# A float32 two-layer adapter kernel by Strassen-like products: another order of the last three products, T2 and T3 made elsewhere, and a reordered x stage

## The chip, the cores and the metric

The kernel runs on the 8 cores of one Trainium2 chip. Each core computes one of the 8 batch entries; the cores do not talk to each other. The metric is the device time in microseconds (us) of the slowest core; lower is better. Engines: TensorE (PE; PEld for its weight loads), VectorE (DVE), ScalarE (ACT), GpSimd (POOL), and SyncE (SP), which only issues transfers. A queue named after an engine (SPq, POOLq) holds the transfers that it issues.

## What is computed

For each batch entry, x is 512 tokens by 2048:

```
B_req = B[adapter_ids]; A_req = A[adapter_ids]          # layer 0, rank 16
x = x + einsum(einsum(x, B_req), A_req)
base  = einsum('bsi,oi->bso', x, weight) + bias          # layer 1, 2048 x 2048
low   = einsum('bsi,bri->bsr', x, a_sel)                 # rank 16
x = x + base + scale * einsum('bsr,bor->bso', low, b_sel)
```

All values are float32. The bulk of the work is the product of x (after layer 0) with the 2048 x 2048 weight. The kernel adds the identity to the weight's diagonal blocks, which gives the "x +" of layer 1.

## The kernel before

**Numbers in two parts.** Each operand is split into a part rounded to fp32r (`hi`, made by ScalarE: "rounding") and the remainder (`lo`, made by VectorE: "rest"). A product is three matmuls: hi x hi, lo x hi, hi x lo.

**Seven products.** The 2 x 2 block product of weight blocks B11, B12, B21, B22 and x blocks A11 to A22 is done with seven block products instead of eight, in the order of line 36: P1, P2, Q5, Q3, N6, N7, N4. Q5's weights are T1 = B11 + B12', N6's are T2 = T1 + B22, N4's add B21 to it, and N7's are T3 = B12' + B22 (B12' is the chunk with output half 1 and input half 0). T1, T2 and N4's weights are made in `sums` by accumulating transfers of POOL (L745), T3 in a raw slot by VectorE (`sum_t3`, L562). Each product is 8 steps; a step is a chunk of 512 KB, 24 matmuls of 256 columns. Two steps fill a pair of output tiles, for some products with a rank-16 product behind (`rank_side`, L828).

**Buffers.** `sums` holds 8 chunks, `w_raw` has 6 slots for raw chunks, and the split weights `w_hi`, `w_lo` have 5 slots. So ScalarE rounds step n once TensorE has finished step n - 5 (`w_used`), VectorE makes the rest of step n (`w_ready`), and TensorE starts it. A raw slot is loaded again (`slot_free`, L273) when its step's rest is done or, for T3's second chunk, when the sum is made. Products use the PSUM banks `first` or `second`; evictions (`save_...`) run on ScalarE for P1 and P2 and on VectorE for the rest, about six steps behind the splitting.

**x stage.** SP loads x in 16 chunks of 256 KB; POOL loads `ids`, computes row numbers and gathers the layers' small matrices: `ba0_raw`, `a1_raw`, and `p1_up` with both layers' up rows. From the first two come `down` (`round_down`, L317, and its rest, L467), which TensorE needs for the z products (`z_part`, L781, L782), 32 matmuls of 512 columns, with `c_parts` (L789) after chunk 9. Behind z, z's rounding and rest, and `up`'s rounding (L338) and rests (L498), TensorE makes 16 corrections (L796); VectorE adds them to x (`add_x1`, L516), and the sum's first half of columns is split for P1 (`round_x1`, `rest_x1`). The first three corrections stand ahead of P1, the others between its matmuls. Only 64 rows of `up`, layer 0's, carry data for the corrections; the others are for the rank products. TensorE begins the kernel with 7 warm-up matmuls (L835).

The order on each engine is that of the code; engines meet only through semaphores.

## Time and profile before

| | before |
|---|---|
| median of 3 runs | 225.27 us (224.03 to 225.99) |
| the profiled execution's own time | 224.69 us |
| span of its slowest core, 7 | 222.7 us (all cores 218.8 to 222.7) |
| PE busy | 191.6 us (86%) |
| DVE busy | 151.1 us (68%) |
| ACT busy | 94.0 us (42%) |
| POOL busy | 35.3 us (16%) |
| moved by DMA | 43.62 MB |

The span runs from the first to the last instruction of a core. Busy shares are means over stages with different limits. The granted clock is the share of 2.4 GHz at which TensorE runs; 0.50 is 1.2 GHz. Lines are those of the kernel before.

### The profile page before, as it was taken

To read this page: it belongs to the slowest core of one execution; us is meant where nothing else is said; L and a number is where in the kernel's file an instruction comes from. 1 tells how busy PE (TensorE), PEld (TensorE's weight loads), DVE (VectorE), ACT (ScalarE), POOL (GpSimd) and SP (SyncE) were. 2 spreads that over 40 slices of the span, in tenths; PEclk is the share of its full clock that TensorE was granted. 3 is DMA by queue.
4 is the path that set the end of the run, shared out by engine and by line. 5 is a ranking of instruction groups with operands and counts; after the bars stand their busy time and mean duration, and the time that the engine had idled before them with its cause. 6 is when DMAs were issued, how large, how long until landed. Compare 5 with 4: busy or idle time off the path is not lost.

```text
span 222.7 us, 3501 instructions; the slowest of 8 cores (218.8 to 222.7 us)
## 1 busy us (share of the span) xinstructions
PE 191.6 (86%) x1456; PEld 183.9 (83%) x1456; DVE 151.1 (68%) x182; ACT 94.0 (42%) x116; POOL 35.3 (16%) x49
## 2 busy tenths in 40 slices
...
GB/s 148 259 342 260 370 333 322 302 160 156 148 190 183 221 244 278 223 172 235 217 299 196 120 178 149 146 180 160 268 312 151 249 224 52 96 85 61 50 47 47
DMA packets 14031, 43.62 MB, mean 196 GB/s; under 512 B 1760, under 2 KB 2784, under 8 KB 13888
## 3 DMA queue, kind: packets, MB, share of 16 engines
...
q14 instruction: 4, 0.03, 0.0%
...
## 4 chain that ended last, share of the span: by engine, by line
PE 67%; DMA 16%; DVE 9%; ACT 3%; issue 2%; SPq 0%; POOL 0%; DVEq 0%; ACTq 0%; POOLq 0%
PE bank L816 20%; PE bank L820 20%; PE bank L818 20%; DMA w_raw<-w_t 10%; DMA ba_raw<-ba_in,rows 4%; DVE w_lo L552 3%; PE bank L828 2%; DMA ids<-ids_in 2%; PE bank L796 2%; DVE w_raw L562 2%; PE bank L781 2%; PE bank L782 1%; DVE up L498 1%; DVE x_raw L516 1%; ACT up L338 1%
## 5 line engine op out<-in xcount | busy, mean ns | idle before, releaser
L816 PE MATMUL bank<-xs_hi,w_hi 128*128 128x256 f32 x448 | 128.9, 288 | 7.1 <-DVE w_lo L552 6.9
L820 PE MATMUL bank<-xs_hi,w_lo 128*128 128x256 f32 x448 | 128.1, 286 | 0.0
L818 PE MATMUL bank<-xs_lo,w_hi 128*128 128x256 f32 x448 | 128.1, 286 | 0.0
L816 PEld LDWEIGHTS bank<-xs_hi,w_hi 128*128 128x128 f32 x448 | 87.2, 195 | 9.0 <-DVE w_lo L552 9.0
L818 PEld LDWEIGHTS bank<-xs_lo,w_hi 128*128 128x128 f32 x448 | 87.4, 195 | 0.6
L820 PEld LDWEIGHTS bank<-xs_hi,w_lo 128*128 128x128 f32 x448 | 87.3, 195 | 0.0
L398 ACT CAST w_hi<-sums 128x1024 fp32r<-128x1024 f32 x32 | 33.2, 1048 | 39.6 <-PE bank L820 31.9
L552 DVE TENSOR_TENSOR w_lo<-sums,w_hi 128x1024 fp32r<-128x1024 f32 x32 | 38.8, 1222 | 14.2 <-ACT w_hi L398 14.2
L398 ACT CAST w_hi<-w_raw 128x1024 fp32r<-128x1024 f32 x24 | 24.9, 1046 | 41.5 <-DVE w_raw L562 15.7
L745 POOL DMA_DIRECT2D sums<-w_t x24 | 21.2, 883 | 104.4 <-DVE w_lo L552 104.3
L552 DVE TENSOR_TENSOR w_lo<-w_raw,w_hi 128x1024 fp32r<-128x1024 f32 x24 | 29.1, 1221 | 8.8 <-ACT w_hi L398 8.7
L781 PE MATMUL bank<-xs_hi,w_hi 128*128 128x512 f32 x16 | 8.2, 510 | 13.1 <-DVE w_hi L467 12.3
L562 DVE TENSOR_TENSOR w_raw<-w_raw 128x1024 f32<-128x1024 f32 x8 | 9.8, 1222 | 13.6 <-DMA w_raw<-w_t 13.6
L460 DVE TENSOR_TENSOR xs_lo<-x_raw,xs_hi 128x512 fp32r<-128x512 f32 x16 | 10.7, 688 | 10.1 <-ACT xs_hi L311 10.0
L781 PEld LDWEIGHTS bank<-xs_hi,w_hi 128*128 128x128 f32 x16 | 3.8, 235 | 16.3 <-DVE w_hi L467 13.0
L365 ACT ACTIVATE xs_hi<-x_raw 128x1024 fp32r<-128x1024 f32 x12 | 12.7, 1056 | 7.9 <-DVE x_raw L516 4.9
L533 DVE TENSOR_TENSOR xs_lo<-x_raw,xs_hi 128x1024 fp32r<-128x1024 f32 x10 | 12.2, 1220 | 1.6 <-ACT xs_hi L365 1.6
L516 DVE TENSOR_TENSOR x_raw<-bank,x_raw 128x512 f32<-128x512 f32 x16 | 10.8, 686 | 2.9 <-PE bank L796 2.9
L796 PE MATMUL bank<-z_rows,up 128*128 128x512 f32 x16 | 7.4, 488 | 5.8 <-DVE up L498 5.8
L311 ACT CAST xs_hi<-x_raw 128x512 fp32r<-128x512 f32 x16 | 9.5, 616 | 5.5 <-DMA x_raw<-x_t 5.1
L621 DVE SCALAR_TENSOR_TENSOR p_up<-p_up,bias_sb,bank 128x256 f32<-128x256 f32 x8 | 3.5, 476 | 10.7 <-PE bank L828 10.7
L796 PEld LDWEIGHTS bank<-z_rows,up 128*128 128x128 f32 x16 | 3.7, 241 | 6.3 <-DVE up L498 6.2
...
## 6 DMA issues: line engine op xcount, KB each, us to landing
...
x_raw<-x_t SPq DMA_DIRECT2D x16, 256.0 KB, 7.9
...
out_t<-v_out POOLq DMA_DIRECT2D x8, 256.0 KB, 6.8
out_t<-q_out POOLq DMA_DIRECT2D x4, 256.0 KB, 2.6
out_t<-p_up SPq DMA_DIRECT2D x4, 256.0 KB, 2.2
ids<-ids_in POOLq DMA_DIRECT2D x1, 4.5 KB, 4.3
```

Of the source, the lines that this page charges most:

```text
L365: nc.scalar.mul(xs(xs_hi, j)[:, at], x_operand[j][:, at], -1.0 if j == N4 else 1.0).then_inc(xop_rounded, 1)
L398: nc.scalar.copy(w_hi[:, n % W_SPLIT], operand(n)).then_inc(w_rounded, 1)
L516: nc.vector.tensor_tensor(x_raw[:, k], correction_banks[k % CORRECTIONS][:], x_raw[:, k], ALU.add).then_inc(x1_added, 1)
L533: nc.vector.tensor_tensor(xs(xs_lo, j)[:, at], x_operand[j][:, at], xs(xs_hi, j)[:, at].bitcast(F32), ALU.subtract).then_inc(xop_ready, 1)
L552: nc.vector.tensor_tensor(w_lo[:, n % W_SPLIT], operand(n), w_hi[:, n % W_SPLIT].bitcast(F32), ALU.subtract).then_inc(w_ready, 1)
L562: nc.vector.tensor_tensor(raw(t3_b12_use(i)), raw(t3_b12_use(i)), raw(t3_b22_use(i)), ALU.add).then_inc(t3_summed, 1)
L745: pool.dma_start(sums[:, i], w_t[c], accum_op=ALU.add).then_inc(t_landed[i], 16)
L781: nc.tensor.matmul(z_bank[:], down[:, k], xs_hi[:, k % KH], start=k == 0, stop=False)
L796: nc.tensor.matmul(correction_banks[k % CORRECTIONS][:], up[:, k * P:(k + 1) * P], z_rows[:], start=True, stop=True).then_inc(correction_d ...
L816: nc.tensor.matmul(to, w_hi[:, slot, kk, at], x_hi, start=begins, stop=False, skip_group_check=True)
L818: nc.tensor.matmul(to, w_hi[:, slot, kk, at], x_lo, start=False, stop=False, skip_group_check=True)
L820: last = nc.tensor.matmul(to, w_lo[:, slot, kk, at], x_hi, start=False, stop=False, skip_group_check=True)
```

## The change

The last products come in the order N6, N4, N7. N4 uses the banks `second`. T2 is summed by VectorE from `sums` and the raw B22 chunk, behind Q3's rests, in place of POOL's eight accumulating transfers and four diagonals. T3 is made in `sums`: its first chunk is loaded there by SP when N4's step is rounded, and VectorE adds B22, which SP has loaded a second time into raw slots. p1_out is finished in two evictions, `save_p` after N4 and `save_out21` after N7; the q_out stores are issued by ACT.

In the x stage SP loads `ids` first and x in ten groups; POOL gathers the up rows of each layer apart (64 rows each), layer 1's after x. `up` is rounded and rested in four pieces of 1024 columns, the first within z, three within P1. Zero matmuls (`keep_warm`) stand ahead of z (56), behind each z part (2) and behind z (12). The corrections read only layer 0's 64 rows. P1's first four steps run in two interleaved pairs, with the corrections between them.

```diff
-P1, P2, Q5, Q3, N6, N7, N4 = range(PRODUCTS)
+P1, P2, Q5, Q3, N6, N4, N7 = range(PRODUCTS)
...
-X_GROUPS = 16 * [1]
+X_GROUPS = (1, 1, 2, 2, 2, 2, 2, 2, 1, 1)
...
+UP_AT = 10
...
-WARM_UP = 7
+WARM_UP = 56
+WARM_Z = 2
+WARM_END = 12
...
         def product_bank(j, n):
-            return (second if j in (Q5, Q3) else first)[n]
...
-            for k in range(KC):
-                sp.dma_start(x_raw[:, k], x_t[:, k]).then_inc(x_landed[k], 16)
+            sp.dma_start(ids[:].rearrange("p a b -> p (a b)"), ids_in).then_inc(ids_landed, 16)
+            for g, size in enumerate(X_GROUPS):
+                k = sum(X_GROUPS[:g])
+                sp.dma_start(x_raw[:, k:k + size], x_t[:, k:k + size]).then_inc(x_landed[g], 16)
...
-                    sp.wait_ge(w_ready, Q3 * STEPS + use - STEPS + 1)
-                elif use % 2 == 0:
-                    sp.wait_ge(w_ready, N7 * STEPS + (use - 2 * STEPS) // 2 + 1)
+                    sp.wait_ge(t2_summed, use - STEPS + 1)
                 else:
-                    sp.wait_ge(t3_summed, (use - 2 * STEPS) // 2 + 1)
+                    sp.wait_ge(t3_summed, use - 2 * STEPS + 1)
...
+            def load_b22_again(i):
+                slot_free(t3_use(i) - W_RAW)
+                load_raw(t3_use(i), chunk(i, 1, 1))
...
+            for i in range(W_RAW):
+                load_b22_again(i)
             for i in range(STEPS):
-                slot_free(t3_b12_use(i) - W_RAW)
-                load_raw(t3_b12_use(i), chunk(i, 1, 0))
-                slot_free(t3_b22_use(i) - W_RAW)
-                load_raw(t3_b22_use(i), chunk(i, 1, 1))
+                sp.wait_ge(w_ready, N4 * STEPS + i + 1)
+                sp.dma_start(sums[:, i], w_t[chunk(i, 1, 0)]).then_inc(t3_landed[i], 16)
+            for i in range(W_RAW, STEPS):
+                load_b22_again(i)
...
-                        act.wait_ge(t_landed[i], 32)
+                    act.wait_ge(t2_summed, i + 1)
...
-                    act.wait_ge(t_landed[i], 48)
+                    act.wait_ge(t_landed[i], 32)
...
+                act.wait_ge(up_ready, 4)
...
+            for n in range(HP):
+                t = KC // 2 + PAIR * n
+                act.wait_ge(out22_saved, n + 1)
+                act.dma_start(out_t[:, t:t + PAIR, HT:TOK], q_out[:, n]).then_inc(out22_stored, 16)
...
+            def sum_t2(i):
+                nc.vector.tensor_tensor(sums[:, i], sums[:, i], raw(b22_use(i)), ALU.add).then_inc(t2_summed, 1)
 
             def sum_t3(i):
-                raw_wait(dve, t3_b12_use(i))
-                raw_wait(dve, t3_b22_use(i))
-                nc.vector.tensor_tensor(raw(t3_b12_use(i)), raw(t3_b12_use(i)), raw(t3_b22_use(i)), ALU.add
-                                        ).then_inc(t3_summed, 1)
+                dve.wait_ge(t3_landed[i], 16)
+                raw_wait(dve, t3_use(i))
+                nc.vector.tensor_tensor(sums[:, i], sums[:, i], raw(t3_use(i)), ALU.add).then_inc(t3_summed, 1)
...
-                    add_diagonal(raw(t3_b12_use(i)), i, t3_diag)
+                    add_diagonal(sums[:, i], i, t3_diag)
...
+            def save_p(n):
+                dve.wait_ge(n4_done, n + 1)
...
+                dve.wait_ge(w_used, N7 * STEPS + 2 * n + 2)
+                dve.wait_ge(p_saved, PAIR * (n + 1))
+                at = p1_out[:, n].rearrange("p h t -> p (h t)")
+                nc.vector.tensor_tensor(at, at, first[n][:], ALU.subtract).then_inc(out21_saved, 1)
...
                     rest_c()
-            rest_up(0)
-            rest_up(1)
+                if k == UP_AT:
+                    rest_up(0, 0)
...
-                if N7 * STEPS <= n + T3_AHEAD < N4 * STEPS:
+                if j == Q3:
+                    sum_t2(i)
+                if N7 * STEPS <= n + T3_AHEAD < ALL_STEPS:
                     sum_t3(n + T3_AHEAD - N7 * STEPS)
...
+            nc.gpsimd.tensor_tensor(rows[0:HALF, 1, 3:4], rows[HALF:P, 0, 2:3], ids[HALF:P, 2, 2:3], ALU.add
+                                    ).then_inc(rows_ready, 1)
+            pool.wait_ge(rows_ready, 2)
...
+            gather(ba0_raw[:].rearrange("p l k r -> p (l k r)"), ba0_in, slice(0, P), 0, ba0_landed)
+            gather(a1_raw[:].rearrange("p k r -> p (k r)"), a1_in, slice(0, P), 1, a1_landed)
+            gather(p1_up[0:HALF], up_in, slice(0, HALF), 2, up_landed[0])
+            pool.wait_ge(x_landed[-1], 16)
+            gather(p1_up[HALF:P], up_in, slice(0, HALF), 3, up_landed[1])
...
-            store11(0)
-            for i in range(STEPS):
-                add_to_sums(i, Q5 * STEPS + i, chunk(i, 1, 1))
-                if i % 2 == 0 and i < 6:
-                    store11(i // 2 + 1)
+            for n in range(HP):
+                store11(n)
...
-                    begins = j in (P1, Q5, N6) and k == 0 and h == 0
+                    begins = j in (P1, Q5, N6, N4) and k == 0 and h == 0
...
+            def keep_warm(count):
+                for n in range(count):
+                    nc.tensor.matmul(second[3][:, 0:HT], z_neg[:, 0:P], z_neg[:], start=True, stop=True)
+
+            pe.wait_ge(z_neg_cleared, 1)
+            keep_warm(WARM_UP)
             pe.wait_ge(cleared, 2)
-            for n in range(WARM_UP):
...
             for k in range(KC):
                 z_part(k)
+                keep_warm(WARM_Z)
                 if k == C_AT:
                     c_parts()
-
-            pe.wait_ge(up_ready, 2)
+            keep_warm(WARM_END)
+
+            pe.wait_ge(up_ready, 1)
             pe.wait_ge(z0_ready, 1)
-            pe.wait_ge(c_ready, 1)
...
-            for n in range(STEPS):
+            for n in (0, 2):
                 pe.wait_ge(w_ready, n + 1)
                 for kk in range(KQ):
-                    pe.wait_ge(xop_ready, P1_ORDER[n] % 2 * KQ + kk + 1)
+                    k = n // 2 * KQ + kk
+                    pe.wait_ge(xop_ready, k + 1)
                     step_k(n, kk)
...
+                    if kk == 0:
+                        pe.wait_ge(w_ready, n + 2)
+                    step_k(n + 1, kk)
+                    correction(CORRECTIONS + k + n // 2)
+                    if k == KQ - 1:
+                        pe.wait_ge(up_ready, 2)
+                        correction(CORRECTIONS + KQ)
+                        cross_term()
+            for n in range(4, STEPS):
+                pe.wait_ge(w_ready, n + 1)
+                for kk in range(KQ):
+                    step_k(n, kk)
+                    if CORRECTIONS + 1 + (n - 2) * KQ + kk < KC:
+                        correction(CORRECTIONS + 1 + (n - 2) * KQ + kk)
+
+            pe.wait_ge(up_ready, 4)
...
+                        if j == N4:
+                            pe.wait_ge(v_saved, PAIR * (i // 2 + 1))
                         if j == N7:
                             pe.wait_ge(out12_saved, i // 2 + 1)
-                        if j == N4:
-                            pe.wait_ge(out22_saved, i // 2 + 1)
```

TensorE, behind the last z part and into P1. Before (z products L781/L782, corrections L796, a step's matmuls L816, L818, L820):

```order
L782 MATMUL bank<-xs_lo,w_hi 128x512
L796 MATMUL bank<-z_rows,up 128x512 x3
L816 MATMUL bank<-xs_hi,w_hi 128x256
L818 MATMUL bank<-xs_lo,w_hi 128x256
L820 MATMUL bank<-xs_hi,w_lo 128x256
L816 MATMUL bank<-xs_hi,w_hi 128x256
L818 MATMUL bank<-xs_lo,w_hi 128x256
L820 MATMUL bank<-xs_hi,w_lo 128x256
L796 MATMUL bank<-z_rows,up 128x512
```

In the changed kernel (z products L801/L802, zero matmuls L855, corrections L816, a step's matmuls L836 on):

```order
L802 MATMUL bank<-xs_lo,w_hi 128x512
L855 MATMUL bank<-z_neg 128x256 x14
L816 MATMUL bank<-z_rows,up 128x512 x3
L836 MATMUL bank<-xs_hi,w_hi 128x256
L838 MATMUL bank<-xs_lo,w_hi 128x256
L840 MATMUL bank<-xs_hi,w_lo 128x256
L836 MATMUL bank<-xs_hi,w_hi 128x256
L838 MATMUL bank<-xs_lo,w_hi 128x256
L840 MATMUL bank<-xs_hi,w_lo 128x256
```

Fourteen zero matmuls now lie between the last z product and the corrections.

VectorE, from the first addition to x into P1's weights. Before (L516 addition to x, L521 rest of x, L552 rest of w, L539 diagonal):

```order
L516 TENSOR_TENSOR x_raw<-bank,x_raw 128x512 x2
L521 TENSOR_TENSOR xs_lo<-x_raw,xs_hi 128x256
L552 TENSOR_TENSOR w_lo<-sums,w_hi 128x1024
L516 TENSOR_TENSOR x_raw<-bank,x_raw 128x512
L521 TENSOR_TENSOR xs_lo<-x_raw,xs_hi 128x256
L539 TENSOR_TENSOR sums<-sums,ident 128x2x128
L516 TENSOR_TENSOR x_raw<-bank,x_raw 128x512
L521 TENSOR_TENSOR xs_lo<-x_raw,xs_hi 128x256
L516 TENSOR_TENSOR x_raw<-bank,x_raw 128x512
L521 TENSOR_TENSOR xs_lo<-x_raw,xs_hi 128x256
L552 TENSOR_TENSOR w_lo<-sums,w_hi 128x1024
```

In the changed kernel (L533 addition, L538 rest of x, L569 rest of w, L515 half a rest of `up`):

```order
L533 TENSOR_TENSOR x_raw<-bank,x_raw 128x512
L569 TENSOR_TENSOR w_lo<-sums,w_hi 128x1024
L533 TENSOR_TENSOR x_raw<-bank,x_raw 128x512
L538 TENSOR_TENSOR xs_lo<-x_raw,xs_hi 128x256
L569 TENSOR_TENSOR w_lo<-sums,w_hi 128x1024
L538 TENSOR_TENSOR xs_lo<-x_raw,xs_hi 128x256
L533 TENSOR_TENSOR x_raw<-bank,x_raw 128x512
L538 TENSOR_TENSOR xs_lo<-x_raw,xs_hi 128x256
L533 TENSOR_TENSOR x_raw<-bank,x_raw 128x512
L538 TENSOR_TENSOR xs_lo<-x_raw,xs_hi 128x256
L533 TENSOR_TENSOR x_raw<-bank,x_raw 128x512 x2
L515 SCALAR_TENSOR_TENSOR up<-p_up,up 16x1024
```

The second chunk's rest of w moved ahead of the second rest of x, and a piece of `up` stands among the x operations.

VectorE, in the middle of the last product but one and its T3 sums. Before (L562 T3 sum in a raw slot, L552 rest, L609 eviction of N6), in N7:

```order
L552 TENSOR_TENSOR w_lo<-w_raw,w_hi 128x1024
L562 TENSOR_TENSOR w_raw<-w_raw 128x1024
L552 TENSOR_TENSOR w_lo<-w_raw,w_hi 128x1024
L562 TENSOR_TENSOR w_raw<-w_raw 128x1024
L609 TENSOR_TENSOR v_out<-bank,v_out 128x512
L552 TENSOR_TENSOR w_lo<-w_raw,w_hi 128x1024
L562 TENSOR_TENSOR w_raw<-w_raw 128x1024
L539 TENSOR_TENSOR w_raw<-w_raw,ident 128x2x128
```

In the changed kernel (L578 T3 sum in `sums`, L569 rest, L630 `save_p`, L556 diagonal), in N7:

```order
L569 TENSOR_TENSOR w_lo<-sums,w_hi 128x1024
L578 TENSOR_TENSOR sums<-sums,w_raw 128x1024
L556 TENSOR_TENSOR sums<-sums,ident 128x2x128
L630 SCALAR_TENSOR_TENSOR p_up<-p_up,bias_sb,bank 128x256 x2
L569 TENSOR_TENSOR w_lo<-sums,w_hi 128x1024
L578 TENSOR_TENSOR sums<-sums,w_raw 128x1024
L569 TENSOR_TENSOR w_lo<-sums,w_hi 128x1024
L578 TENSOR_TENSOR sums<-sums,w_raw 128x1024
```

The sums now read `sums` and a raw slot, and the rests read `sums`.

## Rows read from the trace of the kernel before

**Rows 1.** Cores: the longest span, with its mean granted clock.

```profile
core 7: 222.7 us, clock 0.969
```

**Rows 2.** Chain of waits, core 7: start us, us, what (xN: so many instructions).

```profile
75.10 0.23 PE bank L828 x2
81.08 0.23 PE bank L828 x2
141.61 0.47 PE bank L828 x4
156.40 9.66 DMA w_raw<-w_t
218.92 0.25 PE bank L828 x2
```

**Rows 3.** Timeline of ScalarE, core 7, T3: start, us, line, op, [idle before <- releaser].

```profile
167.42 1.06 ACT L398 CAST w_hi<-w_raw 128x1024 fp32r<-128x1024 f32 x1 [6.91 <-DVE w_raw L562]
```

**Rows 4.** Timeline of TensorE, core 7 first, then core 1, in N7.

```profile
184.13 0.39 PE L816 MATMUL bank<-xs_hi,w_hi 128*128 128x256 f32 x1 [3.20 <-DVE w_lo L552]
181.29 0.38 PE L816 MATMUL bank<-xs_hi,w_hi 128*128 128x256 f32 x1 [1.56 <-DVE w_lo L552]
```

**Rows 5.** Windows, core 7: us, PE, PEld, DVE, ACT, POOL busy, PEclk, DMA share, GB/s.

```profile
186.00:187.00 1.00, 1.00 (x6) 1.00 (x6) 0.96 (x3) 0.05 (x1) 0.00 (x0) 0.50 0.00 0
35.00:36.00 1.00, 0.00 (x0) 0.00 (x0) 0.97 (x2) 0.00 (x0) 0.00 (x0) 0.56 1.00 321
36.30:45.00 8.70, 6.70 (x24) 5.69 (x25) 6.67 (x13) 4.02 (x7) 0.99 (x1) 0.50 0.98 311
```

**Rows 6.** Timeline at the start: POOL, ACT, PE of core 7, then core 4.

```profile
6.83 1.06 POOL L738 DMA_INDIRECT ba_raw<-ba_in,rows  x1 [0.29 <-POOL rows L730]
15.19 0.83 ACT L317 CAST w_hi<-ba_raw 128x768 fp32r<-128x768 f32 x1 [4.17 <-DMA ba_raw<-ba_in,rows]
17.27 0.80 PE L781 MATMUL bank<-xs_hi,w_hi 128*128 128x512 f32 x1 [12.30 <-DVE w_hi L467]
...
7.84 1.06 POOL L738 DMA_INDIRECT ba_raw<-ba_in,rows  x1 [0.29 <-POOL rows L730]
15.49 0.83 ACT L317 CAST w_hi<-ba_raw 128x768 fp32r<-128x768 f32 x1 [3.07 <-DMA ba_raw<-ba_in,rows]
```

**Rows 7.** Chain of waits, core 7, at the start.

```profile
1.32 4.35 DMA ids<-ids_in
21.05 0.43 PE bank L781
21.76 0.23 PE bank L781
...
24.05 1.71 PE bank L789 x16
```

**Rows 8.** Timeline behind z: ACT, DVE, PE of core 7, then PE of core 0.

```profile
30.75 0.58 ACT L342 CAST z_rows<-bank 64x512 fp32r<-64x512 f32 x1
30.76 4.71 DVE L498 SCALAR_TENSOR_TENSOR up<-p_up,up 16x2048 fp32r<-16x2048 f32 x2 [1.03 <-ACT up L338]
39.90 0.58 PE L816 MATMUL bank<-xs_hi,w_hi 128*128 128x256 f32 x1 [2.00 <-DVE w_lo L552]
...
40.61 0.58 PE L816 MATMUL bank<-xs_hi,w_hi 128*128 128x256 f32 x1 [2.00 <-DVE w_lo L552]
```

**Rows 9.** Timeline of VectorE, core 7, in P1 and P2.

```profile
56.61 1.29 DVE L516 TENSOR_TENSOR x_raw<-bank,x_raw 128x512 f32<-128x512 f32 x2
...
67.20 2.38 DVE L552 TENSOR_TENSOR w_lo<-w_raw,w_hi 128x1024 fp32r<-128x1024 f32 x2
```

**Rows 10.** Timeline of VectorE, core 7: Q3's first rest.

```profile
106.20 1.23 DVE L552 TENSOR_TENSOR w_lo<-w_raw,w_hi 128x1024 fp32r<-128x1024 f32 x1 [1.31 <-ACT w_hi L398]
```

**Rows 11.** Timeline of VectorE, core 7: the last eviction.

```profile
219.19 0.87 DVE L621 SCALAR_TENSOR_TENSOR p_up<-p_up,bias_sb,bank 128x256 f32<-128x256 f32 x2 [5.11 <-PE bank L828]
```

**Rows 12.** DMA issues on the page: KB each, us to landing.

```profile
out_t<-p_up SPq DMA_DIRECT2D x4, 256.0 KB, 2.2
```

More of the change, by code:

```diff
@@ L128, in product_bank @@
         def product_bank(j, n):
-            return (second if j in (Q5, Q3) else first)[n]
+            return (second if j in (Q5, Q3, N4) else first)[n]
         ids_landed = sem("ids_landed")
@@ L141, in two_adapter_layers @@
         a1_landed = sem("a1_landed")
-        up_landed = sem("up_landed")
-        x_landed = [sem(f"x_landed{k}") for k in range(KC)]
+        up_landed = [sem(f"up_landed{n}") for n in range(2)]
+        x_landed = [sem(f"x_landed{g}") for g in range(len(X_GROUPS))]
         b11_landed = [sem(f"b11_landed{i}") for i in range(STEPS)]
@@ L176, in two_adapter_layers @@
         t_landed = [sem(f"t_landed{i}") for i in range(STEPS)]
-        t2_diag = sem("t2_diag")
+        t2_summed = sem("t2_summed")
+        t3_landed = [sem(f"t3_landed{i}") for i in range(STEPS)]
         t3_summed = sem("t3_summed")
@@ L220, in raw_wait @@
             engine.wait_ge(w_landed[use % W_RAW], 16 * (use // W_RAW + 1))
+        x_group = [g for g, size in enumerate(X_GROUPS) for _ in range(size)]
         def step_of(i):
@@ L233, in operand @@
                 return raw(b22_use(i))
-            if j == N7:
-                return raw(t3_b12_use(i))
             return sums[:, i]
@@ L438, in _ @@
             round_w(4)
+            round_up(1, 0)
+            round_up(1, 1)
             act.wait_ge(bias_landed, 16)
@@ L609, in save_out12 @@
                 nc.vector.tensor_tensor(at, first[n][:], at, ALU.add).then_inc(out12_saved, 1)
+            def save_p(n):
+                dve.wait_ge(n4_done, n + 1)
+                for h in range(PAIR):
+                    t = PAIR * n + h
+                    nc.vector.scalar_tensor_tensor(
+                        out=p1_out[:, n, h], in0=p1_out[:, n, h], scalar=bias_sb[:, t:t + 1],
+                        in1=second[n][:, h * HT:(h + 1) * HT], op0=ALU.add, op1=ALU.subtract).then_inc(p_saved, 1)
             def save_out22(n):
```

126 lines of the change are left out of this document (47 added, 79 removed).

## The prediction

> **What bounds the kernel now.** I read the cores first, then the chain of waits, then the timeline of each engine, then the windows with TensorE's clock. The profiled execution took 224.69 us and its slowest core spans 222.7 us [rows 1], so 2.0 us lie around the span. The sum is made against this execution; the median of the runs shown, 225.27 us, is 0.6 us longer.
>
> TensorE is the bound. A pair of steps (24 matmuls each) with its rank product costs 81.08 - 75.10 = 5.98 us [rows 2]: 0.12 us for a matmul of 256 columns, 2.88 us for a step. P2 begins at 75.10 + 0.23 - 5.98 = 69.35 us, and the last matmul ends at 218.92 + 0.25 = 219.2 us. Two stretches fall out of the beat.
>
> The first is N7. Q3 ends at 141.61 + 0.47 = 142.1 us [rows 2]. N6 and N7 are 16 steps, 46.1 us, N4 is four pairs, 24.0 us; without a stall the end would be 212.1 us, so 7.05 us are lost. The place is T3. Its two chunks share six raw slots, and a slot is loaded anew only when the step that held it is done with. One load takes 9.66 us [rows 2]; ScalarE stands 6.91 us for the sum behind such a load [rows 3]. TensorE then stands 3.20 us on core 7, and on core 1 1.56 us [rows 4]. A little behind core 7's gap the granted clock is 0.50, which is 1.2 GHz [rows 5].
>
> The second is the start. TensorE waits 12.30 us for the parts of `down`, that is for a gather issued at 6.83 us, rounded from 15.19 us on [rows 6]. Ahead of the gather, `ids` takes 4.35 us among the x loads. The first z products run at 1.2 GHz (0.43 us), the later ones at 2.4 GHz (0.23 us) [rows 7]. z ends at about 30.5 us, a quarter us ahead of its rounding; then the rests of `up` hold VectorE for 4.71 us. P1 starts at 39.90 us [rows 8]. The granted clock falls at 35 to 36 us and is 0.50 up to 45 us [rows 5].
>
> **The change part by part.** *T3.* B22 is loaded a second time into the raw slots, early. T3's other chunk goes straight into `sums`, each load issued when N4's step of that number is rounded; the sum is made six steps later. That leaves 6 x 2.88 = 17.3 us for a load that takes up to 9.66 us [rows 2]. The last two B22 loads also have five steps. I take all of it: **-7.05**; bounds 0 (as late as now) and -7.05. VectorE's share lies beside TensorE: from N4's step 6 to N7's step 5 it has 16 operations of 1.14 us, 4 diagonals of about 0.4 (the size of half an x addition) and 4 save_p of 0.87 [rows 9, 11], 23.3 us in eight steps of 23.0, on top of a lead (next part). So 0.
>
> *T2 on VectorE.* Eight accumulating DMAs and four diagonals go, eight additions of a rest's size come. Two rests take 2.38 us, a new one every 1.14 us [rows 9]. VectorE ends Q3's first rest at 107.4 us [rows 10]; TensorE starts Q3 at 117.2 us: a lead of 9.8 us. Where a diagonal stands ahead of a step, ScalarE waits for VectorE and VectorE then for ScalarE, so additions come in series there. Adding them row by row I get N6's first rest 5 us later than now, 6.6 us ahead of TensorE. So 0; without the lead it would be 8 x 1.14 = 9 us.
>
> *Order of the last products.* TensorE's work is the same and each bank waits for an older eviction: 0. Behind the last matmul stand two additions of 512 columns (1.29 us for two [rows 9]) instead of two halves (0.87 us [rows 11]): **+0.4**. The q_out stores go through ACT's queue, where nothing is left.
>
> *Start, the gather.* `ids` is now SP's first transfer. A lone 256 KB store takes 2.2 us to land [rows 12], `ids` took 4.35 [rows 7]; it is also issued half a us earlier, and POOL gains one small operation. The gather is then issued near 4.3 us, 2.5 us earlier. If it takes as long as now, it lands 2.5 us earlier. Core 4 issues it 1.01 us later than core 7 and has it only 0.30 us later [rows 6]: by this the shift is 0.8 us. If it also passes the x loads that are not yet issued, it is 4.5 us. I take **-2.5**, by the row's own duration. By the Trainium skill, "DMA: Bandwidth & Descriptors", Queues, rings and completion order, each engine takes turns between the queues that it has work for; by this rule too x's backlog would not count and the whole 2.5 us would come, but 8.4 us for 256 KB do not look like a fair turn.
>
> *Start, the z stretch.* Warm-up is 56 matmuls of 256 columns from 1.2 us on: at 0.21 us for the first 4 us, then at 0.12, it ends near 9.7 us. z starts near 14.8 us. The clock now falls 5 us behind z's end [rows 5, 8], so I expect z to begin at 1.2 GHz again, for 4.2 us as now (17.27 to 21.05 + 0.43 us [rows 6, 7]). A part then costs 2 x 0.43 + 2 x 0.21 = 1.28 us, later 2 x 0.23 + 2 x 0.12 = 0.70. Ten parts and c's 1.71 us take 10.6 us, now 25.76 - 17.27 = 8.5: **+2.1**. With the clock up from the start it is +0.45. What follows c is paced by ScalarE and VectorE and stays. The Trainium skill, "TensorE: Matmul & The Clock Gate", The HAM clock gate, calls the slow level the default which activity releases; by this the zero products help only where no idle time lies ahead of them.
>
> *Start, behind z.* Half of a rest of `up` is now inside z and three halves move into P1. Left are z's rounding (0.58 us [rows 8]) and rest, 1.35 us in all, a diagonal (0.35), one addition (0.6), a rest of w (1.14), another addition (0.6) [rows 9], a rest of 256 columns (0.4; it and the diagonal are estimated as half an addition): P1 starts 4.45 us behind z's end instead of 39.90 - 30.5 = 9.4: **-4.95**.
>
> *P1.* It takes 69.35 - 39.90 = 29.4 us now, the half clock included. TensorE's work at 2.4 GHz is 8 x 2.88 + 14 x 0.23 = 26.3 us. But it now wants w's steps 1 and 2, then 3 and 4, in pairs, and VectorE has more to do. Its new order, in us behind P1's start, by [rows 8, 9]: step 2's rest 1.15, two x rests and additions to 4.35, an addition to 4.95, the next (which waits for a correction) to 6.15, a half rest of `up` 7.35, two x rests 8.05, step 3's rest 9.2. TensorE is ready for step 3 at 7.85. Two additions 10.4, two x rests 11.2; step 4's rounding on ScalarE comes only behind the last x rounding and takes to 11.9, the rest to 13.1; TensorE is ready at 9.95. Step 7's rest comes at 26.5, behind two more half rests (TensorE ready at 25.7), step 8's at 30.4 (ready at 29.4), since ScalarE's save_p1 waits for `up_ready` ahead of it. P1 ends at 33.3: **+3.9**. Bounds: -3.1 (no waits) and +6 (the 3.2 us wait brings the low clock back, as in [rows 4]).
>
> Sum: -7.05 + 0.4 - 2.5 + 2.1 - 4.95 + 3.9 = -8.1. When N7 no longer waits, the core that starts last sets the time, as core 0, whose P1 starts at 40.61, 0.7 us behind core 7's [rows 8]: **+0.7**. 224.69 - 7.4 = 217.3 us.
>
> **Rivals.**
> 1. *The clock stays up.* The gather lands so early that warm-up and z nearly meet, and P1's waits are short. z then costs 0.45 instead of 2.1, the gather gives up to 2 us more: 217.3 - 1.65 - 2 = 213.7 us. For it: the gap of 1.56 us on core 1 was borne [rows 4]. Against it: 4.5 of P1's 7 us of waits stand in one cluster.
> 2. *The start gives nothing.* The gather shifts by 0.8 us and P1 takes the +6: 217.3 + 1.7 + 2.1 = 221.1 us. For it: VectorE has nearly no free time in P1.
> 3. *T3 comes late again, and the kernel is slower.* The loads into `sums` cannot go before N4's rounding. Past 17.3 us each us of a load's time goes to TensorE. To eat the gain of 7.4 and 1% more (2.3), a load must take 27 us; the time is then 227 us. Against it: 9.66 us in the fuller stage of today, with 16 loads where 10 will be.
> 4. *The zero products hold no clock* and only lengthen z. That is the +2.1, already in the likeliest case.
>
> **How the numbers follow.** Likeliest, 215.5 to 219 us: 0.50. Rival 1, 213 to 215.5: 0.22. Rival 2, 219 to 223: 0.20. Within 1%, 223 to 227.5 (about what a measurement of this kernel can tell from no change): 0.05, with T3 half cured. Slower: 0.03, rival 3. The range of 213.0 to 221.5 leaves out the tails of the first two rivals and all of the last two cases, together under 0.2.
>
> **What would show it.** T3: no gap of TensorE from P2 to the end, last matmul 142.8 us behind P2's start. T2: N6's first rest 6 to 7 us ahead of TensorE. Gather: issued near 4.3, rounded from 12.7 us on. z: the first product 0.43 us apart from the next, the end near 30 us. P1: starts 4.5 us behind z, waits of 1.35 and 3.15 us ahead of steps 3 and 4, 33 us long. Wrong would be: a wait for loads of `sums` in N7, ScalarE standing in z for the gather of `up`, or a P1 under 30 us.

## The result and the profile after

The changed kernel takes 228.77 us (median of 4 runs, 228.59 to 229.2); the kernel before, run beside it, 225.63 us. The ratio is 1.0152, 95% interval 1.0111 to 1.0194: slower by 1.5%. The forecast was 217.3 us, range 213.0 to 221.5. The profiled execution took 228.66 us. Some executions of every kernel here are slower as a whole, with the cores of one die at a lower granted clock; the ratios leave them out.

The cores of the kernel after: the longest and the shortest span, with the mean granted clock.

```profile
core 4: 226.9 us, clock 0.947
core 1: 224.9 us, clock 0.954
```

The cores lie within 2 us (before, 218.8 to 222.7 us), so no single core explains the loss. I go through core 4 in order of time.

The start, timeline of core 4, to be held against [rows 6]:

```profile
2.85 0.19 POOL L753 TENSOR_TENSOR rows<-ids 128x3 int32<-128x3 int32 x1 [0.89 <-DMA ids<-ids_in]
3.88 1.18 POOL L762 DMA_INDIRECT ba_raw<-ba_in,rows  x1 [0.31 <-POOL rows L758]
6.66 0.90 POOL L762 DMA_INDIRECT p_up<-up_in,rows  x1 [0.30 <-issue]
14.06 0.83 ACT L325 CAST w_hi<-ba_raw 128x768 fp32r<-128x768 f32 x1 [1.93 <-DMA ba_raw<-ba_in,rows]
16.16 0.83 ACT L325 CAST w_hi<-a_raw 128x768 fp32r<-128x768 f32 x1 [1.26 <-DMA a_raw<-a_in,rows]
17.55 0.77 PE L801 MATMUL bank<-xs_hi,w_hi 128*128 128x512 f32 x1 [7.75 <-issue]
18.12 0.63 PE L802 MATMUL bank<-xs_lo,w_hi 128*128 128x512 f32 x1
18.55 0.63 PE L855 MATMUL bank<-z_neg 128*128 128x256 f32 x2
```

The gather is issued at 3.88 us instead of 6.8 to 7.8, but `down`'s parts are rounded from 14.06 and 16.16 us: on this core the second part, `a1`, now comes 2.1 us behind the first, and z starts at 17.55 us. Over the 8 cores z's first product comes at 16.92 us in the mean, before at 17.29.

From z's first product to z's rounding it takes 15.75 us in the mean, before 13.66; from there to P1 4.99, before 9.15. P1 starts 2.4 us earlier (37.66 and 40.09). Then it takes 40.2 to 41.6 us, before 28.9 to 29.5. TensorE's gap ahead of P1 and the gaps in it, timeline of core 4 after:

```profile
38.29 0.36 PE L836 MATMUL bank<-xs_hi,w_hi 128*128 128x256 f32 x1 [2.48 <-DVE xs_lo L538]
51.39 0.39 PE L836 MATMUL bank<-xs_hi,w_hi 128*128 128x256 f32 x1 [0.88 <-DVE w_lo L569]
55.23 0.58 PE L836 MATMUL bank<-xs_hi,w_hi 128*128 128x256 f32 x1 [2.86 <-DVE w_lo L569]
76.71 0.39 PE L836 MATMUL bank<-xs_hi,w_hi 128*128 128x256 f32 x1 [0.88 <-DVE w_lo L569]
```

The windows of core 4, TensorE alone (us, length, PE busy and matmuls, PEclk, DMA share, GB/s):

```profile
36.00:39.00 3.00, 0.71 (x6) 1.00 1.04 382
39.00:45.00 6.00, 5.96 (x23) 0.50 1.04 309
45.00:53.00 8.00, 6.49 (x35) 0.93 0.76 216
53.00:59.00 6.00, 3.77 (x14) 0.50 0.88 140
59.00:80.00 21.00, 20.12 (x137) 0.99 0.54 90
80.00:222.00 142.00, 142.00 (x1188) 1.00 0.54 156
```

In P1 the granted clock is 0.50 twice, from 39 and from 53 us: right behind the gap ahead of P1 and in the wait of 2.86 us. Before, it is low once in P1, up to 45 us [rows 5]. The last row is the products half: from 80 to 222 us TensorE never stands still.

A third thing is in no gap. The timeline of TensorE around one correction, core 4 after, at 2.4 GHz; PEld rows are weight loads, of which some are left out:

```profile
59.70 0.28 PE L838 MATMUL bank<-xs_lo,w_hi 128*128 128x256 f32 x1
59.82 0.28 PE L840 MATMUL bank<-xs_hi,w_lo 128*128 128x256 f32 x1
60.03 0.18 PEld L816 LDWEIGHTS bank<-z_rows,up 64*128 64x128 f32 x1
60.03 0.50 PE L816 MATMUL bank<-z_rows,up 64*128 64x512 f32 x1
60.46 0.19 PEld L836 LDWEIGHTS bank<-xs_hi,w_hi 128*128 128x128 f32 x1 [0.25 <-issue]
60.46 0.39 PE L836 MATMUL bank<-xs_hi,w_hi 128*128 128x256 f32 x1
60.69 0.28 PE L838 MATMUL bank<-xs_lo,w_hi 128*128 128x256 f32 x1
```

The same place of the kernel before, core 7:

```profile
51.75 0.28 PE L820 MATMUL bank<-xs_hi,w_lo 128*128 128x256 f32 x1
51.75 0.19 PEld L796 LDWEIGHTS bank<-z_rows,up 128*128 128x128 f32 x1
51.87 0.39 PE L796 MATMUL bank<-z_rows,up 128*128 128x512 f32 x1
52.10 0.28 PE L816 MATMUL bank<-xs_hi,w_hi 128*128 128x256 f32 x1
52.22 0.27 PE L818 MATMUL bank<-xs_lo,w_hi 128*128 128x256 f32 x1
```

Read the starts. Before, from the last product ahead of the correction to the second behind it: 0.47 us. After: 60.69 - 59.82 = 0.87 us.
### The profile page after: what moved, and what is told of

It reads as the page before. It is cut to its first block, busy times and chain, and to the rows that moved or that the text cites. A ratio compares the mean times of both kernels' runs of the same rounds, so it can differ in the third digit from the quotient of the medians.

```text
span 226.9 us, 3692 instructions; the slowest of 8 cores (224.9 to 226.9 us)
## 1 busy us (share of the span) xinstructions
PE 206.5 (91%) x1549; PEld 196.7 (87%) x1549; DVE 162.3 (72%) x193; ACT 96.3 (42%) x119; POOL 25.5 (11%) x38
## 4 chain that ended last, share of the span: by engine, by line
PE 70%; DVE 4%; DVEq 1%; ACT 0%; issue 0%
PE bank L836 23%; PE bank L838 22%; PE bank L840 22%; PE bank L848 2%; DVE w_lo L569 2%; PE bank L816 1%; DVE up L515 1%; DVE x_raw L533 1%; DVE xs_lo L550 1%; DVEq L80 1%; ACT xs_hi L375 0%; DVE q_out L638 0%
## 5 line engine op out<-in xcount | busy, mean ns | idle before, releaser
L836 PE MATMUL bank<-xs_hi,w_hi 128*128 128x256 f32 x448 | 130.2, 291 | 7.1 <-DVE w_lo L569 4.6
L836 PEld LDWEIGHTS bank<-xs_hi,w_hi 128*128 128x128 f32 x448 | 87.3, 195 | 11.8 <-issue 6.1
L405 ACT CAST w_hi<-sums 128x1024 fp32r<-128x1024 f32 x40 | 41.7, 1047 | 52.7 <-PE bank L840 48.0
L569 DVE TENSOR_TENSOR w_lo<-sums,w_hi 128x1024 fp32r<-128x1024 f32 x40 | 48.7, 1222 | 16.7 <-ACT w_hi L405 16.3
L775 POOL DMA_DIRECT2D sums<-w_t x16 | 13.9, 866 | 94.3 <-DVE w_lo L569 94.3
L405 ACT CAST w_hi<-w_raw 128x1024 fp32r<-128x1024 f32 x16 | 16.5, 1045 | 18.7 <-DVE w_raw L556 11.8
L569 DVE TENSOR_TENSOR w_lo<-w_raw,w_hi 128x1024 fp32r<-128x1024 f32 x16 | 19.3, 1222 | 4.7 <-ACT w_hi L405 4.7
L855 PEld LDWEIGHTS bank<-z_neg 128*128 128x128 f32 x100 | 16.7, 223 | 3.0 <-DVE z_neg L646 1.2
L476 DVE TENSOR_TENSOR xs_lo<-x_raw,xs_hi 128x512 fp32r<-128x512 f32 x16 | 10.6, 687 | 12.0 <-ACT xs_hi L319 11.9
L855 PE MATMUL bank<-z_neg 128*128 128x256 f32 x100 | 17.1, 313 | 1.2 <-DVE z_neg L646 1.2
L533 DVE TENSOR_TENSOR x_raw<-bank,x_raw 128x512 f32<-128x512 f32 x16 | 10.9, 687 | 9.6 <-PE bank L816 9.5
L801 PE MATMUL bank<-xs_hi,w_hi 128*128 128x512 f32 x16 | 7.8, 486 | 7.8 <-issue 7.8
L375 ACT ACTIVATE xs_hi<-x_raw 128x1024 fp32r<-128x1024 f32 x12 | 12.7, 1056 | 3.9 <-DVE x_raw L590 3.0
L801 PEld LDWEIGHTS bank<-xs_hi,w_hi 128*128 128x128 f32 x16 | 3.5, 221 | 8.5 <-issue 7.9
L573 DVE TENSOR_TENSOR sums<-sums,w_raw 128x1024 f32<-128x1024 f32 x8 | 9.8, 1220 | 0.0
L578 DVE TENSOR_TENSOR sums<-sums,w_raw 128x1024 f32<-128x1024 f32 x8 | 9.7, 1218 | 0.0
## 6 DMA issues: line engine op xcount, KB each, us to landing
x_raw<-x_t SPq DMA_DIRECT2D x6, 512.0 KB, 14.8
```

The source lines that it names most:

```text
L375: nc.scalar.mul(xs(xs_hi, j)[:, at], x_operand[j][:, at], -1.0 if j == N4 else 1.0).then_inc(xop_rounded, 1)
L405: nc.scalar.copy(w_hi[:, n % W_SPLIT], operand(n)).then_inc(w_rounded, 1)
L476: nc.vector.tensor_tensor(xs_lo[:, k % KH], x_raw[:, k], xs_hi[:, k % KH].bitcast(F32), ALU.subtract).then_inc(x_ready, 1)
L533: nc.vector.tensor_tensor(x_raw[:, k], correction_banks[k % CORRECTIONS][:], x_raw[:, k], ALU.add).then_inc(x1_added, 1)
L569: nc.vector.tensor_tensor(w_lo[:, n % W_SPLIT], operand(n), w_hi[:, n % W_SPLIT].bitcast(F32), ALU.subtract).then_inc(w_ready, 1)
L775: pool.dma_start(sums[:, i], w_t[c], accum_op=ALU.add).then_inc(t_landed[i], 16)
```

## The experiments

Ratios are to the kernel before, run beside each. Stretches are read from the profiled execution; a mean is over its 8 cores.

**1. The products half alone.** The kernel before with the new order of products, T2, T3, evictions and stores, the x stage untouched:

```diff
-P1, P2, Q5, Q3, N6, N7, N4 = range(PRODUCTS)
+P1, P2, Q5, Q3, N6, N4, N7 = range(PRODUCTS)
... (with sum_t2, sum_t3 into `sums`, save_p, the stores on ACT)
```

> Before with the products' half of the change alone (order N6, N4, N7; T2 on VectorE; T3 in sums; stores on ACT), x stage as before. Theory T (T3's loads were the stall, nothing new stalls): N7's 7.05 us go, the tail costs 0.4, so 225.3 - 6.6 + 0.7 (latest starter) = 219.4 us, ratio 0.974, no gap of TensorE behind P2. Rival (T2's additions or the new order cost what T3 gives): 225 us or more.

219.65 us, 0.9692 (0.9645 to 0.9739). P1 takes 29.25 us and the last matmul comes 142.6 us behind P2's start. This half does what the prediction says: about -7 us.

**2. The x stage alone.** The complement.

> The other half of the change alone: the x stage as changed (`ids`, x loads, rows of each layer, pairs of steps, zero matmuls), the last products as before. If the two halves add up: ratio 1.0152 / 0.969 = 1.047, P1 41 us long, and TensorE's gaps in N7 as before. By the prediction's terms for the x stage (-2.5 + 2.1 - 4.95 + 3.9 = -1.45 us): ratio 0.994.

234.57 us, 1.0402 (1.0324 to 1.048); the product with experiment 1 is 1.008, and with the two intervals 0.996 to 1.021, which holds the whole change's 1.0152. P1 takes 40.98 us. So the loss is all in the x stage.

**3. The 64-row form in the kernel before.**

```diff
-  correction_banks[k % CORRECTIONS][:], up[:, k * P:(k + 1) * P], z_rows[:],
+  correction_banks[k % CORRECTIONS][:], up[0:HALF, k * P:(k + 1) * P], z_rows[0:HALF],
```

> Before with one line changed: the 16 corrections read 64 rows of up and z_rows instead of 128. Theory A (a 64-row matmul among 128-row ones costs TensorE some 0.4 us more each at 2.4 GHz, since its weight load no longer hides behind the matmul ahead): +5 to +8 us, 231 us. Rival B (P1's length in the changed kernel comes from VectorE's order and the pairing alone): no change, 225.5 us.

233.71 us, 1.0301 (1.0235 to 1.0367). One line costs 3%. P1 takes 34.7 to 36.9 us instead of 29.2. In P1 stand 13 of the 16 corrections, and 13 x 0.40 is 5.2 us; the stretch grew by 7.1 in the mean. At 1.2 GHz one costs 0.59 more (1.44 us from the last product ahead to the second behind it, instead of 0.85), and more of P1 runs at 1.2 GHz. The windows of TensorE, core 7 of this run:

```profile
42.00:53.00 11.00, 11.00 (x38) 0.50 0.73 166
53.00:70.00 17.00, 17.00 (x103) 0.96 0.70 105
```

The clock is low to past 53 us here, before up to 45 [rows 5].

**4. The form with the clock held.** To part the two, the same line in a kernel of experiment 10 (the products half, `ids` first, 92 zero matmuls ahead of z and 50 behind it), where zero matmuls bridge much of the idle time.

> The kernel with the products half, `ids` first and 92 and 50 zero matmuls (P1 27.8 us where the clock holds), with the corrections on 64 rows. Theory A (each correction among the products costs 0.40 us more in this form): P1 27.8 + 13 x 0.40 = 33.0 us long, with the clock at 2.4 GHz; ratio 0.975 to 0.982. Rival (the form costs by keeping the clock low, as when it came back only at 51 to 56 us in the kernel before with 64 rows): P1 28 to 29.5 us long where the clock is up, ratio 0.954 to 0.962.

222.3 us, 0.9853 (0.9815 to 0.9891). The windows of TensorE, core 5 and then core 3:

```profile
36.00:48.00 12.00, 11.75 (x72) 1.00 1.03 300
48.00:66.00 18.00, 18.00 (x124) 1.00 0.91 167
...
36.00:48.00 12.00, 12.00 (x41) 0.50 1.01 297
48.00:66.00 18.00, 18.00 (x114) 0.99 0.77 131
```

On core 5, alone of the eight, the clock stays up through P1, which takes 31.2 us, 3.5 more than the 27.8 with 128 rows (there five cores keep it in P1): that is the form alone. It is less than the 5.2 expected. The 27.8 hold 1.5 us of small waits beside TensorE's 26.3, and the sum fits if the longer corrections fill these: 26.3 + 13 x 0.40 = 31.5. On core 3 the clock is low to past 47 us and P1 takes 36.7 us. The form costs both ways. Why the clock stays low longer with it is not settled.

**5. The changed kernel with 128 rows.** Rows 64 to 127 of `up` are zeroed at the start; layer 1's pieces are made only behind the corrections that read them:

```diff
+                if layer == 1:
+                    act.wait_ge(correction_done, KC // 2 * (half + 1))
...
+            nc.gpsimd.memset(up[HALF:P].bitcast(F32), 0.0).then_inc(up_cleared, 1)
... (with the corrections on `up` and `z_rows` whole, and the fourth piece of `up` moved to step 8)
```

> After with the corrections reading 128 rows again. up's rows 64 to 127 are zeroed first (GpSimd), so layer 1's two pieces are rounded only when the corrections that read them are done. Theory A: 16 corrections give back 0.4 us each and the additions of x wait less, P1 36 us instead of 41.6, in all -5 to -8 us, 222 us. Rival B: within 1 us of 228.8.

227.54 us, 1.0046 (1.0018 to 1.0073): faster than the change, by 1% and not by the 2 to 3% expected. P1 takes 38.7 to 39.9 us. The repair brought its own wait; TensorE's gaps in P1, core 6 of this run:

```profile
49.27 0.39 PE L841 MATMUL bank<-xs_hi,w_hi 128*128 128x256 f32 x1 [1.07 <-DVE w_lo L573]
53.11 0.48 PE L841 MATMUL bank<-xs_hi,w_hi 128*128 128x256 f32 x1 [2.86 <-DVE w_lo L573]
73.81 0.58 PE L841 MATMUL bank<-xs_hi,w_hi 128*128 128x256 f32 x1 [2.92 <-DVE w_lo L573]
```

The third row, 0.88 us in the changed kernel, is now 2.92: the piece of `up` that I moved there holds step 8's rest back. The low clock at P1's start is shorter, too: on this core, and much the same on the others, it is back up at 43.0 us, 4.6 behind P1's start; in the changed kernel on core 4, and much the same on five others, at 45.9, 7.6 behind it. This repair is not clean; the next is cleaner.

**6. 128 rows and all of `up` ahead of P1, the paired order kept.**

```diff
-                if k == UP_AT:
-                    round_up(0, 0)
+            for n in range(4):
+                round_up(n // 2, n % 2)
             round_z0()
... (the rests alike; corrections on 128 rows; layer 1's gather behind x's fourth load)
```

> The changed kernel, but all four pieces of `up` are prepared ahead of z's rounding, as the kernel before does with its two, and the corrections read all 128 rows again; steps 0 to 3 stay interleaved in pairs. Theory U (the form of the corrections and the pieces of `up` inside P1 make P1 long, the pairs do not): P1 starts 3 to 4.5 us later than in the changed kernel, is 29 to 32 us long instead of 41.4, ratio to the kernel before 0.975 to 0.99. Theory O (the paired order of steps 0 to 3 is what P1 pays for, by waits for step 3 and 4's rests and the low clock behind them): P1 stays 34 to 37 us long with a gap of 2 us or more, ratio 1.00 to 1.01.

226.23 us, 1.0077 (1.0041 to 1.0113). P1 takes 34.5 us in the mean, 6.7 less than after, 5.3 more than in experiment 1, which has before's order. Both theories hold a part. What is given back stands ahead of P1, which starts at 41.61 us instead of 37.66. The gaps of core 1:

```profile
52.42 0.38 PE L830 MATMUL bank<-xs_hi,w_hi 128*128 128x256 f32 x1 [1.32 <-DVE w_lo L566]
56.27 0.58 PE L830 MATMUL bank<-xs_hi,w_hi 128*128 128x256 f32 x1 [2.87 <-DVE w_lo L566]
```

These are the two waits that the prediction worked out at 1.35 and 3.15 us. They belong to the paired order.

**7. What the long wait does to the clock.** A first try put 24 zero matmuls behind the first four steps, and 45 instead of 12 behind z, 18 more ahead of P1:

> The changed kernel with more zero matmuls: 45 instead of 12 behind z, 18 between the first corrections and P1, 24 ahead of step 4, where TensorE waits 2.9 us. Theory L (each of the two waits brings back the low clock, which costs 2.5 to 3 us behind it): granted clock at 2.4 GHz through P1, P1 35 to 37 us long instead of 41.2, ratio 0.988 to 0.996. Rival (the low clock costs little, the waits and the 64-row form make up the whole): P1 39.5 to 42 us long, ratio 1.008 to 1.02.

232.92 us, 1.0347 (1.0279 to 1.0414), a miss by my own placing: the wait of 2.9 us stands ahead of the fourth step, inside the pair, and the 24 came behind it; the others moved P1 from 37.7 to 41.2 us. It still shows one thing: with the clock at 1.00 from P1's start to that wait, P1 took 42.0 us in the mean with 2.8 us of zero matmuls in it (24 x 0.117), so 39.2 without. P1's first two steps took 10.3 us on every core, in the changed kernel 12.7 in the mean and 13.1 on core 4: that is what the low clock at P1's start costs, 2.4 and 2.8 us. (Behind the wait the clock stayed low a little longer, which took some of it back.) The second try put them in the right place and nowhere else:

```diff
                     if kk == 0:
+                        if n == 2:
+                            fill(24)
                         pe.wait_ge(w_ready, n + 2)
... (with the definition of `fill`)
```

> The changed kernel with one addition: 24 zero matmuls right ahead of the wait of 2.86 us for the rest of P1's fourth step, where the granted clock falls. Theory L (the wait brings back the low clock, and that costs 2 to 3 us behind it): the clock stays at 2.4 GHz behind that wait, P1 38.5 to 39.5 us long instead of 41.2, ratio 1.002 to 1.008. Rival (the low clock there costs nothing, since VectorE's next rests are late anyway): P1 40.8 to 42 us long, ratio 1.012 to 1.018.

226.41 us, 1.0046 (1.0013 to 1.0079). P1 takes 38.8 us in the mean instead of 41.2. The windows of core 4:

```profile
39.00:45.00 6.00, 6.00 (x21) 0.50 1.04 305
51.00:55.00 4.00, 3.97 (x31) 1.00 0.65 105
55.00:61.00 6.00, 6.00 (x39) 1.00 0.72 119
```

The wait is as long as before, but TensorE is not idle in it, and the clock stays up. From the third step's start to P1's end it takes 26.5 us instead of 28.5; the other 0.4 us lie ahead of the wait, where four cores of this run, against two, had a shorter low clock. So the wait of 2.86 us costs 2.0 us once more behind it. This is the mechanism of the prediction's upper bound for P1 ("+6"), which it held less likely.

**8. The zero matmuls in z.** The changed kernel with `WARM_Z = 0` and `WARM_END = 0`.

> The changed kernel without the zero matmuls between z's products and behind z (the 56 of the warm-up stay). Theory Z (they only lengthen z): z's end 1.5 to 3 us earlier, P1 length unchanged near 41.4, ratio 1.002 to 1.008. Rival (they keep the clock up to P1, or z's end is set by ScalarE and VectorE): same z end or a longer stretch at 1.2 GHz in P1, ratio 1.012 to 1.025.

225.72 us, 1.004 (1.0012 to 1.0068). z's first product to its rounding takes 13.46 us instead of 15.75, and P1 is as long as in the changed kernel within 0.6 us. The 56 ahead of z stayed. Behind an idle time of 7.75 us the others only lengthen z.

**9. The gather.** First the x loads: the changed kernel with 16 single loads.

```diff
-X_GROUPS = (1, 1, 2, 2, 2, 2, 2, 2, 1, 1)
+X_GROUPS = 16 * (1,)
```

> After with x loaded in 16 transfers of 256 KB as before, instead of ten, six of them 512 KB. Theory G (x's longer packets take the engines from the gathers of ba and a, which land at 14.1 and 16.2 us although issued 3 us earlier): both land 1.5 to 2.5 us earlier, z and P1 begin as much earlier, 227 us. Rival H (the gathers land when most of x has, whatever its packets): no change, 228.8 us.

227.72 us, 1.0056 (1.0017 to 1.0095); z's first product at 16.13 us in the mean, 0.8 earlier (the cores lie between 15.0 and 17.9, in the changed kernel between 16.1 and 17.6, so this is rough). Then `ids` alone, on top of experiment 1:

```diff
+            sp.dma_start(ids[:].rearrange("p a b -> p (a b)"), ids_in).then_inc(ids_landed, 16)
             for k in range(KC):
...
-            pool.dma_start(ids[:].rearrange("p a b -> p (a b)"), ids_in).then_inc(ids_landed, 16)
```

> The kernel before with the products half of the change (0.969), plus `ids` as SP's first transfer, all else in the x stage as before. By the prediction's term for the gather (-2.5 us): ratio 0.958. Theory Q (the gather lands when x's backlog lets it, nearly whenever it is issued): gather issued near 3.8 us, first product of z 0 to 1 us earlier than before (16 to 17.5 us), ratio 0.964 to 0.969.

216.27 us, 0.963 (0.9572 to 0.9689). Timeline of core 7:

```profile
3.62 1.18 POOL L744 DMA_INDIRECT ba_raw<-ba_in,rows  x1 [0.31 <-POOL rows L736]
12.45 0.83 ACT L318 CAST w_hi<-ba_raw 128x768 fp32r<-128x768 f32 x1 [1.06 <-DMA ba_raw<-ba_in,rows]
13.18 0.83 ACT L318 CAST w_hi<-a_raw 128x768 fp32r<-128x768 f32 x1
14.52 0.79 PE L777 MATMUL bank<-xs_hi,w_hi 128*128 128x512 f32 x1 [9.61 <-DVE w_hi L469]
```

z starts at 14.39 us in the mean, 2.9 earlier than before: Theory Q falls, and the prediction's -2.5 us is right for this edit alone. (The rule of the Trainium skill that the prediction named, "DMA: Bandwidth & Descriptors", Queues, rings and completion order, that each engine takes turns between its queues, agrees with these rows.) Something else in the new x stage takes it back. I suspected the gather of `up`, which no longer waits for an x tile:

```diff
-                if n == 2:
-                    pool.wait_ge(x_landed[5], 16)
```

> The kernel with the products half and `ids` first (0.963; first product of z at 14.0 to 14.9 us), but POOL no longer waits for the sixth x tile ahead of the gather of `up`, which thus follows the two gathers of `down` at once, as in the changed kernel. Theory G3 (the gather of `up` shares the queue with a1's and holds z back): first product of z at 15.5 to 17.5 us, ratio 0.967 to 0.975. Rival X (only the form of the x loads held the changed kernel's z back): first product of z stays at 14.0 to 15.0 us, ratio 0.960 to 0.966.

216.67 us, 0.9617 (0.9555 to 0.9679), first product at 14.2 to 14.9 us: an early gather of 128 rows does no harm. But the changed kernel's early gather has 64 rows:

```diff
-X_GROUPS = (1, 1, 2, 2, 2, 2, 2, 2, 1, 1)
+X_GROUPS = 16 * (1,)
...
+            pool.wait_ge(x_landed[5], 16)
             gather(p1_up[0:HALF], up_in, slice(0, HALF), 2, up_landed[0])
```

> The changed kernel with 16 single x loads (first product of z at 15.0 to 17.9 us), and its first gather of `up`, of 64 rows, held until the sixth x tile is there, as before. Theory G64 (the gather of 64 rows right behind those of `down` holds the last of them back): parts of `down` rounded from 12.2 and 13.0 us, first product at 14.0 to 15.0 us, 1 to 2 us earlier. Rival (something else in the new x stage holds it): first product stays at 15.0 to 17.9 us.

226.27 us, 1.0043 (1.0013 to 1.0073). First product at 14.4 to 14.8 us on all cores; run with 16 loads and the early gather, 15.0 to 17.9. Timeline of core 7:

```profile
11.69 0.90 POOL L762 DMA_INDIRECT p_up<-up_in,rows  x1 [5.75 <-DMA x_raw<-x_t]
12.49 0.83 ACT L325 CAST w_hi<-ba_raw 128x768 fp32r<-128x768 f32 x1 [0.42 <-DMA ba_raw<-ba_in,rows]
13.23 0.83 ACT L325 CAST w_hi<-a_raw 128x768 fp32r<-128x768 f32 x1
14.62 0.77 PE L802 MATMUL bank<-xs_hi,w_hi 128*128 128x512 f32 x1 [4.21 <-issue]
```

So two things held `a1` back, the paired x loads (0.8 us) and a gather of 64 rows right behind it (1.6 us). How 64 rows do that and 128 don't isn't shown. The kernel's time moved less than z's start: the two ratios can't be told apart.

**10. A version that beats both.** Experiment 1 with zero matmuls ahead of z and behind it, none between the products:

```diff
-WARM_UP = 7
+WARM_UP = 112
+WARM_END = 72
... (with `keep_warm` and its two places)
```

> The kernel before with the products half of the change (0.969), plus zero matmuls alone: 112 of 256 columns ahead of z and 72 between z and the wait for `up`, no others. Theory W (they hold the clock at 2.4 GHz): z's first products are 0.23 us apart, z is 1.5 to 2 us shorter, P1 runs at 2.4 GHz from its start and is 26.3 to 27.5 us long instead of 29.2; ratio 0.950 to 0.955. Rival V (products of zeros hold no clock, the prediction's rival 4): z's first products stay 0.43 us apart, P1 stays 29.2 us long, ratio 0.965 to 0.972.

222.17 us (218.26 the fastest), too uneven for a ratio. P1 takes 28.24 us in the mean, 1.0 less than in experiment 1, but starts 2.5 us later behind z's rounding: 72 are too many. Then with `ids` first, 92 and 50:

> The kernel before with the products half of the change, `ids` as SP's first transfer, 92 zero matmuls ahead of z and 50 behind it, corrections on all 128 rows, P1 in its old order. Theory W (zero matmuls hold the clock; 72 behind z were too many and moved P1 back): first products of z 0.23 us apart, P1 27 to 28.5 us long and starting near 36 us, ratio 0.948 to 0.956. Rival (the zero matmuls give nothing that P1 keeps): ratio as with `ids` first alone, 0.960 to 0.966.

216.16 us, 0.9545 (0.9445 to 0.9645). And with 42, the kernel in which nothing of the rest of the new x stage is left:

> The kernel with the products half, `ids` first, and zero matmuls (0.9545, interval 0.9445 to 0.9645), with 42 instead of 50 behind z. Theory W: P1 starts 0.9 us earlier and stays 27.8 us long, ratio 0.948 to 0.955. Rival (the start of P1 is set by VectorE's rests, not by the zero matmuls): same start, ratio as with 50, or the clock falls ahead of P1 and P1 is 28.5 us or longer.

215.24 us, 0.9535 (0.9497 to 0.9573), 4.6% faster than before. The windows of TensorE of the kernel with 50, core 0, where the clock never falls:

```profile
14.00:28.00 14.00, 12.69 (x70) 1.00 0.99 323
28.00:36.00 8.00, 5.54 (x43) 1.00 0.99 338
36.00:46.00 10.00, 9.66 (x70) 1.00 1.03 301
```

P1 takes 27.8 us there. Of eight cores three keep the clock through, the others lose it in z or near P1, where VectorE's or x's waits leave gaps. Over `ids` alone (0.963) the gain is 1%, and the two intervals just touch. 42 instead of 50 is no gain: P1 starts 9.0 us behind z's rounding instead of 9.2 and is 28.8 us long instead of 28.1.

## Why the prediction was wrong, step by step

| step | predicted, us | slowest core, us | mean of 8, us | where |
|---|---|---|---|---|
| T3 | -7.05 | -7.1 | -5.1 | P2's start to the last matmul: 142.6, before 149.7 (mean 147.7) |
| tail | +0.4 | +0.7 | +0.6 | last matmul to the end of the span: 4.5, before 3.8 |
| gather | -2.5 | +0.3 | -0.4 | z's first product |
| z stretch | +2.1 | +2.3 | +2.1 | first product to z's rounding |
| behind z | -4.95 | -4.2 | -4.2 | z's rounding to P1 |
| P1 | +3.9 | +12.1 | +11.9 | length of P1 |

The slowest cores are core 7 before and core 4 after. Their terms add up to +4.2 us, the difference of their spans (222.7 and 226.9 us); those of the means to +5.0 (220.9 and 225.95). The two medians differ by less, 3.1 us. T3 gave the other cores less than core 7, which waited longest for it.

**T3, T2 and the order of the products** held, the tail cost 0.3 us more than predicted. No core has a gap from P2 on, and T3's loads came in time: rival 3's mechanism is excluded, though its sign came true.

**The gather** failed at "if it takes as long as now": the same duration was taken for a gather with other neighbours. It is right for the move of `ids` (experiment 9) and was undone by two edits that the prediction had not priced, the x loads in pairs and a gather of 64 rows no longer held back.

**The z stretch**: z began at 1.2 GHz, 0.43 us apart, and took 2.1 us more, as worked out. (With the clock up, ten parts of 0.70 us and c's 1.71 are 8.7 us, so rival 1's +0.45 should have been +0.2.) Rival 4 is right for the matmuls between the products. It isn't right for zero matmuls in general: where they reach up to z's first product it runs at 2.4 GHz (experiment 10). The changed kernel's 56 end 7.75 us too early.

**P1** is the step that decides. It was given 33.3 us, 26.3 of work and 7.0 of waits, and took 41.2. In parts for core 4, 41.4 us: TensorE's work 26.3 as predicted; the gaps 0.88 + 2.86 + 0.88 = 4.6, ahead of steps 3, 4 and 8, where 1.35, 3.15 and 1.0 were predicted; the 64-row form, at 2.4 GHz, 13 x 0.40 = 5.2 (the fourteenth product of 0.23 us, `cross_term`, keeps its 128 rows); the low clock at P1's start 2.8 and behind the long wait 2.0 (experiment 7). Together 40.9; the other 0.5 us are not traced.

Three terms are missing from the prediction's 33.3. First, it took "14 x 0.23" from the corrections of 128 rows, although the change makes 13 of the 14 64-row ones: an edited operation was priced by its unedited row. Second, it put the low clock at P1's start at nothing, although [rows 5] show it up to 45 us. Third, it saw the long wait but left the clock behind it to a bound. Two figures bear out the first: experiment 3 costs 3% with that line alone, and experiment 4 has 3.5 us for it where the clock is held. Rival 2 pointed the right way (a late gather, P1 at +6), but without the 64-row form it stopped at 221.1 us.

The last term, +0.7 for the latest starter, can't be told from the spread of the cores. The chance of "slower", 0.03, hung on a single mechanism, T3; the x stage with its three unpriced edits (the 64-row corrections, the paired x loads, the early gather of 64 rows) had none.
